# Two cross-attentions on a tuned eight-core kernel: values as the stationary operand in the first, the value fold in pieces in the second

## What was changed

In the first attention the block-diagonal values become the stationary operand and the turned probabilities the moving one, so the product has the features in the partitions: the turn on PE and the copy on ACT go. The sums come from four more products by unit, with a block of ones. The division is done by unit (128x64) in place of by tile. The bias row of the query product is loaded from ACT's queue and multiplied earlier. The context's norm and two splits of second-layer weights move from DVE to POOL, and one split on DVE moves into its wait for the norm. In the second attention the value fold is done in three pieces around the turn and the scores, in another bank, and the order of the last turns and values changes.

```diff
...
-        vblock = sb("vblock", [P, HEADS0, 36])
+        vblock, part_ones = sb("vblock", [P, HEADS0, 32]), sb("part_ones", [P, 4, HD0])
...
-        LO_ENGINE = [["PPDP", "PPPP", ""], ["DDDPP", "DDDPP", "PPDDD"]]
+        LO_ENGINE = [["PPDP", "PPPP", ""], ["DDDPP", "PPDPP", "PPDDD"]]
...
+        value_bank = (up_ps[:, 0, 0:P], m_ps[:, 1, 0:P], up_ps[:, 1, 0:P], m_ps[:, 0, 0:P])
...
@@ tensor: start, bias of the query product
-            pe.matmul(m_ps[:, 0, 0:CTX0], wq_t, ctx0_t, start=True, stop=True).then_inc(kp_mm, 1)
-            warm(3)
+            pe.matmul(m_ps[:, 1, 0:CTX0], wq_t, ctx0_t, start=True, stop=True).then_inc(kp_mm, 1)
+            pe.wait_ge(ld_rows, 16)
+            pe.wait_ge(pool_consts, 3)
+            for t in range(TILES):
+                pe.matmul(q_bank[t], rows_sb[:, 2 * P:3 * P], ones_row[:, 0:P], start=True, stop=False)
+            warm(1)
...
             spread_keys(0)
-            pe.wait_ge(kp_done, 1)
-            pe.wait_ge(ld_rows, 16)
-            pe.wait_ge(pool_consts, 3)
-            for t in range(TILES):
-                pe.matmul(q_bank[t], rows_sb[:, 2 * P:3 * P], ones_row[:, 0:P], start=True, stop=False)
...
@@ tensor: first attention, values
-            warm(2)
-
-            for t in range(TILES):
+            warm(3)
+
+            def values(u):
+                t, half = u // 2, u % 2
                 by_block = probs_t[:, t, :].rearrange("p (q c l) -> p q c l", q=4, c=4)
-                pe.wait_ge(vblock_done, 2)
-                for i in range(4):
-                    pe.wait_ge(turn_done, 2 * t + i // 2 + 1)
+                pe.wait_ge(turn_done, u + 1)
+                for i in range(2):
                     for c in range(4):
-                        mm = pe.matmul(up_ps[32 * i:32 * i + 32, t, 36 * c:36 * c + 36], by_block[:, i, c, :], vblock[:, 4 * t + i, :],
-                                       start=True, stop=True, tile_position=(0, 32 * i))
+                        pe.matmul(value_bank[u][32 * c:32 * c + 32, 32 * i:32 * i + 32], vblock[:, 4 * t + 2 * half + i, :],
+                                  by_block[:, 2 * half + i, c, :], start=True, stop=True, tile_position=(0, 32 * c))
+                for c in range(4):
+                    mm = pe.matmul(value_bank[u][32 * c:32 * c + 32, 64:128], part_ones[:, :, :].rearrange("p g e -> p (g e)"),
+                                   by_block[:, 2 * half:2 * half + 2, c, :], start=True, stop=True, tile_position=(0, 32 * c))
                 mm.then_inc(value_mm, 1)
-            turn_bank = (m_ps[:, 2, 0:P], m_ps[:, 0, 0:P])
-
-            def turn_attended(t):
-                pe.wait_ge(o_done, t + 1)
-                pe.transpose(turn_bank[t], o_rows[:, t, :], ident).then_inc(o_turned, 1)
+
+            pe.wait_ge(vblock_done, 2)
+            values(0)
+            values(1)
+            values(2)
+            warm(1)
+            values(3)
 
             pe.wait_ge(xn_of["ctx"], 1)
             pe.transpose(acc_ps[:, 0:KEYS], xn["ctx"][0:KEYS, 0, :], ident[0:KEYS, 0:KEYS]).then_inc(xnt_mm["ctx"], 1)
-            turn_attended(0)
-            turn_attended(1)
             for t in range(TILES):
-                pe.wait_ge(o_t_done, t + 1)
+                pe.wait_ge(o_t_done, 2 * t + 2)
                 pe.matmul(xa_bank[t], o_t[:, t, :], out_t, start=False, stop=True).then_inc(out_mm, 1)
+                if t == 0:
+                    warm(3, m_ps[:, 2, :])
...
@@ tensor: second attention
             mm.then_inc(fold_k_mm, 1)
-            warm(2)
+            def values_fold(pairs):
+                for k in pairs:
+                    rows, c = slice(64 * (k % 2), 64 * (k % 2) + 64), k // 2
+                    mm = pe.matmul(acc_ps[rows, c * P:(c + 1) * P], v1_pair[:, k, :, :].rearrange("p h j -> p (h j)"), wo1[:, k, :],
+                                   start=True, stop=(k > 0))
+                    if k == 0:
+                        pe.matmul(acc_ps[0:2 * KEYS, 0:P], ones_row[:, P - KEYS:P + KEYS], rows_sb[:, P:2 * P], start=False, stop=True)
+                return mm
+
+            pe.wait_ge(y_done, TILES)
+            pe.wait_ge(kv_done, 4)
+            pe.wait_ge(ld_wo1, 16)
+            values_fold(range(0, 3))
             turn_rows("l1", lat_bank)
-            warm(1)
+            values_fold(range(3, 4))
...
-            for k in range(8):
...
+            values_fold(range(4, 8)).then_inc(fold_v_mm, 1)
...
             rows_before(0)
+            warm(1, m_ps[:, 1, :])
             turn1(0)
+            rows_before(1)
             turn1(1)
-            rows_before(1)
+            values1(0)
             turn1(2)
-            values1(0)
             turn1(3)
             values1(1)
             values1(2)
...
@@ scalar: the query bias's load; the copies of the turned result go; fold_v after the four exponentials
             act.dma_start(keys_in[:, :], keys_d).then_inc(ld_keys, 16)
+            act.dma_start(rows_sb[:, :], rows_d).then_inc(ld_rows, 16)
...
-            for t in range(TILES):
-                act.wait_ge(o_turned, t + 1)
-                act.activation(o_t[:, t, :], (m_ps[:, 2, 0:P], m_ps[:, 0, 0:P])[t], ACT.Copy).then_inc(o_t_done, 1)
...
@@ vector
+            def inverse_sums(u):
+                dve.wait_ge(value_mm, u + 1)
+                dve.reciprocal(den_inv[:, u // 2, 64 * (u % 2):64 * (u % 2) + 64], value_bank[u][:, 64:128]).then_inc(den_done, 1)
+
+            def attended(u):
+                dve.wait_ge(den_done, u + 1)
+                cols = slice(64 * (u % 2), 64 * (u % 2) + 64)
+                dve.tensor_tensor(o_t[:, u // 2, cols], value_bank[u][:, 0:64], den_inv[:, u // 2, cols], ALU.mult).then_inc(o_t_done, 1)
+
             turn_probs(0)
             turn_probs(1)
-            norm_rows("ctx", 0, ctx1[:, :], KEYS)
             turn_probs(2)
+            inverse_sums(0)
             turn_probs(3)
-
-            for t in range(TILES):
...
-            split_low(dve, 0, 0, 2, wlo_dve)
+            inverse_sums(1)
+            attended(0)
+            attended(1)
+            inverse_sums(2)
+            inverse_sums(3)
+            attended(2)
+            attended(3)
...
-            rows_and_norm("f0", out_mm, xa_bank, lambda: None)
+            rows_and_norm("f0", out_mm, xa_bank, lambda: split_low(dve, 0, 0, 2, wlo_dve))
...
-            split_low(dve, 1, 1, 0, wlo_dve)
-            split_low(dve, 1, 1, 1, wlo_dve)
...
@@ gpsimd
+            pool.wait_ge(rstd_of["ctx"], 1)
+            pool.wait_ge(ld_ctx1, 16)
+            pool.tensor_scalar(xn["ctx"][0:KEYS, 0, :], ctx1[:, :], mv["ctx"][0:KEYS, 0, 0:1], rstd["ctx"][0:KEYS, 0:1],
+                               ALU.subtract, ALU.mult).then_inc(xn_of["ctx"], 1)
...
             inverse_sigma("l1")
+            split_low(pool, 1, 1, 0, wlo_pool)
+            scale_weights(pool, 1, 1, 1)
...
+            less_high(pool, 1, 1, 1, wlo_pool)
             inverse_sigma("f1")
```

More of the change, by code:

```diff
@@ L171, in build_program @@
         row_max = sb("row_max", [P, TILES, 16])
-        den_inv, o_rows, o_t = sb("den_inv", [P, TILES, 16]), sb("o_rows", [P, TILES, P]), sb("o_t", [P, TILES, P])
-        xa = sb("xa", [P, TILES, P])
+        o_t = sb("o_t", [P, TILES, P])
+        xa, x2_cols = sb("xa", [P, TILES, P]), sb("x2_cols", [P, TOK])
+        den_inv = x2_cols[:, :].rearrange("p (t d) -> p t d", t=TILES)
         ghi, glo = sb("ghi", [P, E0 + E1], F16), sb("glo", [P, E0 + E1], F16)
@@ L225, in build_program @@
         x2 = kp_spread[:, :, :].rearrange("p n c -> p (n c)").rearrange("p (t d) -> p t d", t=TILES)
-        x2_t = o_rows[:, :, :].rearrange("p t d -> p (t d)")
+        x2_t = x2_cols[:, :]
         ld_first, ld_keys, ld_late, ld_rows, ld_ctx1 = (sem(n) for n in ("ld_first", "ld_keys", "ld_late", "ld_rows", "ld_ctx1"))
@@ L245, in build_program @@
             sem(n) for n in ("score_mm", "mask_done", "max_done", "shift_done", "exp_done", "turn_done", "value_mm"))
-        den_done, o_done, o_turned, o_t_done, out_mm, xa_done = (sem(n) for n in ("den_done", "o_done", "o_turned", "o_t_done", "out_mm", "xa_done"))
+        den_done, o_t_done, out_mm, xa_done = (sem(n) for n in ("den_done", "o_t_done", "out_mm", "xa_done"))
         whi_done = [[sem(f"whi{y}_{k}") for k in range(3)] for y in (0, 1)]
-        LO_ENGINE = [["PPDP", "PPPP", ""], ["DDDPP", "DDDPP", "PPDDD"]]
+        LO_ENGINE = [["PPDP", "PPPP", ""], ["DDDPP", "PPDPP", "PPDDD"]]
         wlo_dve, wlo_pool = ([[sem(f"wlo_{e}{y}_{k}") if e in LO_ENGINE[y][k] else None for k in range(3)] for y in (0, 1)] for e in "DP")
@@ L367, in _ @@
             sp.dma_start(late[:, :], late_d).then_inc(ld_late, 16)
-            sp.dma_start(rows_sb[:, :], rows_d).then_inc(ld_rows, 16)
             sp.dma_start(ctx1[:, :], ctx1_d).then_inc(ld_ctx1, 16)
@@ L665, in _ @@
                           start=True, stop=True).then_inc(score1_mm, 1)
-            pe.wait_ge(kv_done, 4)
-            pe.wait_ge(ld_wo1, 16)
-            for k in range(8):
```

(23 more changed lines are left out.)

## The computation

```python
x = x + xattn0(layernorm(x), ctx, ctx, mask)   # 16 heads of 8, 32 keys
x = x + ffn0(layernorm(x))                     # 32 experts, top 6, and a shared one
x = x + xattn1(layernorm(x), ctx)              # 16 heads of 64, 32 keys, exp clipped
x = x + ffn1(layernorm(x))                     # 4 live experts of 704, top 2

def xattn0(q, k, v, mask):      # q, k and v all go through wq
    qp, kp, vp = (a @ wq.T + wq_b for a in (q, k, v))
    # (tokens, 128) is reshaped to (heads, tokens, 8), so a "head" is 16 tokens' rows
    attn = softmax(where(mask, 0, qh @ kh.T / sqrt(8)))
    return (attn @ vh).reshape(q.shape) @ out_w.T + out_b

def xattn1(x, ctx):
    attn = softmax(clip(ln(x) @ Wq @ (ln(ctx) @ Wk).T / 8, -11, 11))
    return (attn @ (ln(ctx) @ Wv)) @ Wo + bo
```

## Where the time went without the edit

| | before |
|---|---|
| time, median of 3 runs | 89.9 us (89.09 to 91.7) |
| time of the profiled execution | 90.03 us |
| its span on the slowest core (core 0) | 88.5 us |
| spans of the eight cores | 87.2 to 88.5 us |
| granted TensorE clock, by core | 0.961 to 1.0 |
| busy, PE / DVE / ACT / POOL | 78.8 / 59.3 / 51.2 / 54.1 us |
| share of the chain that ended last: PE / DVE / issue / ACT / POOL | 67 / 13 / 9 / 4 / 2% |

### Profiler output for the unedited kernel

How to read it: one execution, slowest core, us unless ns; L and a number is a source line. 1 busy time by engine, 2 the same in 40 slices (tenths; PEclk the granted TensorE clock), 3 DMA queues, 4 the chain that set the end, 5 groups by cost and what they waited for, 6 DMA issues and landing times.

```text
span 88.4 us, 2332 instructions; the slowest of 8 cores (87.2 to 88.5 us)
## 1 busy us (share of the span) xinstructions
PE 78.8 (89%) x619; PEld 58.7 (66%) x619; DVE 59.3 (67%) x175; ACT 51.2 (58%) x110; POOL 54.1 (61%) x63
## 2 busy tenths in 40 slices
PE   2999894978998999999998999979998999999960
PEld 1447772732786878888786668735866877768940
DVE  2284969784577599889726298654679969975410
ACT  2317923477699899200077447895969395854400
POOL 6031357897999996895003035089999296899900
PEclk9999999999999999999999999999999999999999
DMA  0979998999997200890690000000000000000001
GB/s 9 259 193 242 299 315 279 334 316 324 331 349 296 93 0 0 265 386 13 189 438 26 0 0 0 0 0 7 0 0 4 0 11 0 0 0 0 7 0 59
DMA packets 3102, 11.14 MB, mean 126 GB/s; under 512 B 489, under 2 KB 1042, under 8 KB 2578
## 3 DMA queue, kind: packets, MB, share of 16 engines
q1 hardware_dynamic: 2946, 10.84, 37.3%
q10 hardware_dynamic: 144, 0.15, 0.6%
HBM read 10.86 MB, written 0.13 MB: 124 GB/s over the span
## 4 chain that ended last, share of the span: by engine, by line
PE 67%; DVE 13%; issue 9%; ACT 4%; POOL 2%; DVEq 1%; ACTq 0%; POOLq 0%
PE acc_ps L582 10%; PE up_ps L555 6%; PE acc_ps L398 5%; PE up_ps L557 5%; PE up_ps L556 5%; PE acc_ps L590 3%; PE acc_ps L592 2%; PE acc_ps L591 2%; PE up_ps L468 2%; PE m_ps L428 2%; PE m_ps L569 2%; DVE probs L978 2%; POOL rstd_f L1263 2%; PE up_ps L671 2%; PE gate_ps L527 2%
## 5 line engine op out<-in xcount | busy, mean ns | idle before, releaser
L329 POOL TENSOR_TENSOR w_raw<-w_raw,weight_scale 128x512 f32<-128x512 f32 (+1 forms) x13 | 15.2, 1173 | 0.8 <-ACT w1hi L752 0.8
L1307 POOL TENSOR_TENSOR hid_lo<-wkv_sb,hid_hi 128x512 f16<-128x512 f32 x10 | 12.1, 1237 | 3.0 <-ACT hid_hi L816 3.0
L1142 DVE SCALAR_TENSOR_TENSOR wkv_sb<-up_ps,silu 128x512 f32<-128x512 f32 (+1 forms) x12 | 7.8, 662 | 3.0 <-PE up_ps L557 3.0
L816 ACT ACTIVATE hid_hi<-wkv_sb 128x512 f16<-128x512 f32 x10 | 6.3, 628 | 5.5 <-DVE wkv_sb L1142 5.5
L582 PE MATMUL acc_ps<-wkv_sb,w_raw 128*128 128x256 f32 x38 | 9.5, 384 | 0.0
L336 POOL TENSOR_TENSOR w0lo<-w_raw,w0hi 128x512 f16<-128x512 f32 (+1 forms) x7 | 8.6, 1226 | 0.9
L398 PE MATMUL acc_ps<-zeros 128*128 128x512 f16 (+1 forms) x29 | 9.1, 442 | 0.0
L752 ACT ACTIVATE w1hi<-w_raw 128x512 f16<-128x512 f32 (+1 forms) x15 | 8.7, 646 | 0.0
L336 POOL TENSOR_TENSOR w1lo<-w_raw,w1hi 128x640 f16<-128x640 f32 (+1 forms) x6 | 8.2, 1364 | 0.9
L582 PEld LDWEIGHTS acc_ps<-wkv_sb,w_raw 128*128 128x128 f32 x38 | 6.7, 190 | 1.1 <-issue 0.3
L317 DVE SCALAR_TENSOR_TENSOR w1lo<-w_raw,w1hi 128x512 f16<-128x512 f32 x9 | 7.2, 819 | 0.0
(11 more groups left out here) (283 smaller groups left out, 217.8 us busy)
## 6 DMA issues: line engine op xcount, KB each, us to landing
w_raw<-w_gate SPq DMA_DIRECT2D x1, 1408.0 KB, 16.9
w_raw<-w_up SPq DMA_DIRECT2D x1, 1408.0 KB, 5.8
w_raw<-w_down SPq DMA_DIRECT2D x1, 1408.0 KB, 5.7
wkv_sb<-wkv SPq DMA_DIRECT2D x1, 1024.0 KB, 9.7
w_raw<-w_gate SPq DMA_DIRECT2D x3, 256.0 KB, 6.1
w_raw<-w_up SPq DMA_DIRECT2D x1, 576.0 KB, 11.3
w_raw<-w_down SPq DMA_DIRECT2D x1, 576.0 KB, 13.5
w_raw<-w_up SPq DMA_DIRECT2D x2, 256.0 KB, 11.8
```

The costliest lines, as they stand in the source:

```text
L329: engine.tensor_tensor(raw[:, cols], raw[:, cols], weight_scale[:, :].broadcast_to((P, cols.stop - cols.start)), ALU.mult).then_inc(scaled, 1)
L1142: done = dve.scalar_tensor_tensor(hid[:, r, 0:w], factor, COMB * (SW if n in FLOAT_STEPS else 1.0), silu[:, step_of(n)[1], 0:w], op0=ALU.m ...
L1307: pool.tensor_tensor(hid_lo[:, n % RING, :], hid[:, n % RING, :], hid_hi[:, n % RING, :], ALU.subtract).then_inc(lo_done, 1)
```

## Timing with the edit

New time over old: 1.0217, so slower.

The changed kernel takes 91.77 us (median of 4 runs, 91.58 to 92.1) against 89.93 us (median of 4 runs) before: ratio 1.0217, 95% interval 1.0159 to 1.0275. It is slower, by 1.84 us; whether by more than 2% stays open, as the interval reaches from 1.6 to 2.8%. The profiled execution took 92.1 us, with a span of 90.5 us on its slowest core.

What follows compares the result with a forecast made beforehand. PE was taken to set the first attention's end, DVE's last product to hold the second's last turn. Gains of 0.5 (first attention), 0.1 (early bias) and 0.1 (second attention) sum to 0.7 of 89.9: 89.2 us, range 88.0 to 90.4.

Steps and rivals of the forecast that it cites:

- The two splits on POOL fit its idle time: Second attention: the two splits of second-layer weights moved to POOL fit its idle time; no cost was put on them.
- The first attention: First attention: last `o_t` at about 18.3 instead of 18.80, a gain of 0.5 us passed on to the context product.
- the first term: First attention: removing the turn and the copy saves about 1.0 us from the turn's start to 18.80, gaps included.
- the new products: First attention: PE's entries rise from 64 to 96, expected to cost 0.4 to 0.6 us more behind the last turned unit.
- The price used: First attention: 0.037 us for each PE entry, from the old row; 1.2 us more for the added entries at that price.
- reciprocals: First attention, DVE: each grows from 16 to 64 columns, 0.26 us to an estimated 0.3 to 0.5; four instead of two.
- The early bias: Query product's bias row, loaded and multiplied earlier: a gain of perhaps 0.1 us, as DVE is busy when first turned rows come.
- The fold: Second attention: the 1.7 us value fold leaves PE's way ahead of the turns of probabilities; net gain 0.1 us.
- A delay of the turn: Second attention: three fold pieces (about 1.0 us) replace two warm matmuls and may delay the turn at 49.30 by 0.25 us.
- The new order behind the last product: Second attention: the last turn waits for DVE's product, ending at 55.45; only the order behind it shortens, by 0.3 us.
- the forecast of 0.7 us gained: Whole kernel: the summed gain of 0.7 us of 89.9, giving 89.2 us.
- The way to the other side: Entries at 0.037 us and reciprocals at 0.5 put the last `o_t` at 19.6; with the second attention's later turn, 90.9 us.

## Review

### Why the prediction was wrong

**The main cause.** The change is slower because DVE and POOL (GpSimd) hold each other up, and two splits of weights (the low float16 part of a float32 block) given to POOL made them meet on the path that sets the end. From the first masked scores to the result the kernel before took 74.35 us on a core at full granted clock and the changed one 76.34, 1.99 more. The last product of the second attention's probabilities on DVE took 1.43 us instead of 0.43 on all eight cores, as POOL's subtraction of 1.16 us had begun 0.01 us earlier. With these two splits alone put back on DVE, the product took 0.43 us, the same stretch 74.80, 1.54 less, and the kernel 89.79 and 90.0 us in its two undisturbed executions (timed apart), against 91.77 us changed and 89.93 before. With one more split moved out of a wait of DVE, as told below, the stretch was 74.46. With the two splits alone moved to POOL in the kernel before, the product took 1.43 us and the stages around it 0.97 us more. The Trainium skill, page "SBUF — State Buffer", section "SBUF: two separate sides", says that VectorE and GpSimd share a pair of ports as an exclusive lock: where a VectorE instruction has two inputs in SBUF, as this product has, and the GpSimd one reads SBUF, whichever starts first holds it for its whole instruction. The trace agrees in order and nearly in size: waiting 1.15 us for the end of POOL's subtraction and then 0.43 of its own would make 1.58, and 1.43 was measured.

**"The two splits on POOL fit its idle time": the step that failed.** POOL did have the time: its first three operations ended before its own next work was due. But idle time of POOL isn't free time where DVE is on the path. The step counted POOL's time, put the wait of DVE at nothing, and didn't ask what DVE does meanwhile. With the subtraction moved into a gap of 1.2 us ahead of POOL's products, the last product was at 0.43 us again, but a clip on DVE took 0.78 instead of 0.28 us, and 0.49 of the 1.00 us was lost again there. Left on DVE, both splits took 1.29 us and fitted in front of the next row statistics.

**A move that the prediction passed over.** A DVE split of 0.69 us was put into DVE's wait for the norm, while POOL takes the power that this norm waits for. The power took 1.06 instead of 0.69 us and its stage 2.17 instead of 1.81. With the split moved out of that wait the stage was 1.82.

**A third meeting, later.** From the first gate product to the first up product of the second feed-forward the changed kernel needs 7.49 us, the kernel before 7.07 on six cores and 7.58 on two. With the splits back on DVE it was 7.01. Neither kernel has more work than the other here: whichever of DVE and POOL comes first makes the other wait, and DVE's two subtractions took 2.25 against 1.60 us. With the splits on POOL in the kernel before, it stayed at 7.07 on all full-clock cores but one, so this 0.42 us hangs on small shifts ahead of it, and what tips it in each kernel stays open.

**The first attention: a gain of 0.2 us in place of 0.5.** The prediction took 1.0 us off for the turn and the copy that go and gave 0.5 back to matmuls and reciprocals. The rows of the kernel before give 0.82 for the first term (17.98 to 18.80 on core 0). The stage from the last turned unit to the row statistics fell by 0.32 us, 3.01 to 2.69, in each kernel with the new values, but the stage ahead of it grew by 0.10: a reciprocal of 0.56 us now stands on DVE ahead of the last turn. Core 4, before and then changed:

```profile
15.08 2.05 PE L468 MATMUL up_ps<-vblock,probs_t 128*32 128x36 f32 x64 [1.19 <-DVE probs_t L997]
...
15.40 1.00 DVE L997 STREAM_TRANSPOSE probs_t<-probs 128x256 f32<-128x256 f32 x2
...
18.43 0.28 ACT L792 ACTIVATE o_t<-m_ps 128x128 f32<-128x128 f32 x1 [0.50 <-PE m_ps L475]
```

```profile
16.22 0.39 DVE L1005 STREAM_TRANSPOSE probs_t<-probs 128x256 f32<-128x256 f32 x1
...
16.91 0.29 PE L471 MATMUL m_ps<-probs_t,part_ones 128*32 128x64 f32 x7
...
18.36 0.22 DVE L1014 TENSOR_TENSOR o_t<-m_ps,x_cols 128x64 f32<-128x64 f32 x1
```

From the end of the last turned unit to the end of the values it was 0.73 us before (16.40 to 17.13) and 0.59 changed (16.61 to 17.20), so the new products cost nothing there, where 0.4 to 0.6 had been put. A unit of 24 entries takes 0.33 us (starts 15.18, 15.50 and 15.83 on core 4), so 0.014 us an entry. The price used, 0.037, was read on core 0, where the granted clock was 0.70 and then 0.50 in these stretches; a full-clock core of before had 64 entries in 2.05 us, 0.032 each. From there to the last `o_t` it was 1.58 us before and 1.38 changed: of the turn and the copy that went, all but 0.20 was taken by DVE, whose reciprocals took 0.49 to 0.56 us each (0.3 to 0.5 was estimated) and stand in one queue with the products behind them.

**The early bias: no gain shown.** The prediction gave it 0.1 us. The first masked scores started between 10.14 and 11.59 us on the eight cores before (mean 10.62) and between 9.90 and 11.68 changed (mean 10.63). Beside that scatter a gain of 0.1 us can't be seen, and no run undid the bias alone.

**The fold: a loss of 0.3 us in place of a gain of 0.1.** Three pieces of the value fold now stand ahead of the turn of the normed rows. A delay of the turn by 0.25 us was priced, and it was 0.29. The new order behind the last product was to give 0.3 and gave 0.12: with the splits on DVE its stage is 2.64 us against 2.76. The stage ahead of the last product grew by 0.03, and the one from the normed rows to the first gate product by 0.10, which went away with the fold in one piece. So the forecast of 0.7 us gained fails even without the meetings of DVE and POOL: with them out of these stages the stretch was 74.46 against 74.35. A rise of 0.07 us between the first gate product and the second attention's row statistics has no cause shown.

**The way to the other side.** The prediction's slower case, 90.9 us, rested on dear matmuls and reciprocals. The time came out slower still, but not by that way: the stage of the values gained 0.32 us in every run with the new values.

### What to carry to other kernels

- Before giving work to POOL because it is idle there, look at what DVE does in the same stretch. If DVE is on the path, each meeting can cost it most of the length of POOL's instruction. Work of DVE itself, placed right behind its last operation on the path, can be cheaper than the same work on an idle neighbour.
- Take the price of an operation from a core and a stretch at full granted clock, and compare stages core by core: here they agreed within some hundredths of a microsecond, where the whole times of the kernel before moved by more than two (89.09 to 91.7).

### What the runs showed that was not expected

**The loser waits for whole instructions, and either engine can lose.** DVE's product went from 0.43 to 1.43 us beside a POOL subtraction, a clip with one tensor input from 0.28 to 0.78, and POOL's power on 2 elements a partition from 0.69 to 1.06 beside a DVE split. In each the loser ended 0.12 to 0.15 us sooner than the winner's end plus its own time alone: the product ended 0.28 us behind the subtraction, the clip 0.15, the power 0.57 behind the split.

**TensorE's clock fell in the old values.** The windows of the kernel before on core 0 (columns: stretch, its length, busy time of PE, PEld, DVE, ACT and POOL, granted clock, DMA share, GB/s):

```profile
14.00:17.00 3.00, 2.31 (x64) 2.27 (x65) 2.34 (x8) 1.46 (x3) 2.48 (x6) 0.70 0.96 266
17.00:20.00 3.00, 2.74 (x13) 1.75 (x15) 1.81 (x6) 1.74 (x4) 2.33 (x2) 0.50 0.98 336
```

A granted clock of 0.50 is the 1.2 GHz level. It fell to that level during and after the old value products on cores 0 and 7, where the stage to the row statistics took 3.81 us instead of 3.01. Just ahead of the fall, from 14 to 15 us, PE was busy for 0.32 us on core 0; what decides the fall isn't shown, as core 1's PE did nothing from 15 to 16 us and kept 1.00. Of 16 cores in the two traces with the old values four had 3.81 us and one 3.45; of 64 cores in the eight traces with the new ones all had 2.69. In the changed kernel the clock was 1.00 in this stretch on all cores of the profiled execution; on cores 0 and 3 it fell to about half earlier, between 8 and 12 us.

**A lower mean clock came late in the program.** In the kernel with splits, fold and norm's split put back, all eight cores had a mean granted clock of 0.848 to 0.866, yet 1.00 up to 24 us, then 0.91 to 0.93 from 24 to 30 us. Windows of core 5:

```profile
10.00:20.00 10.00, 8.61 (x141) 5.43 (x141) 8.37 (x27) 5.72 (x12) 6.71 (x10) 1.00 0.98 311
30.00:40.00 10.00, 10.00 (x68) 8.20 (x67) 7.85 (x13) 5.81 (x12) 8.37 (x8) 0.81 0.42 147
```

So even there the stages of the first attention could be compared.
